# GpSimd's order in the slots of a cross-attention: low half of the probabilities ahead of the split of the context

### Which function is being tuned?

```python
def _L0_xattn_ref(x, context, Wq, Wk, Wv, Wo):
    q = (x @ Wq).reshape(B, L, H, DH).transpose(0, 2, 1, 3)
    k = (context @ Wk).reshape(B, R, H, DH).transpose(0, 2, 1, 3)
    v = (context @ Wv).reshape(B, R, H, DH).transpose(0, 2, 1, 3)
    scores = jnp.einsum('bhld,bhrd->bhlr', q, k) * SCALE
    attn = jax.nn.softmax(scores, axis=-1)
    out = jnp.einsum('bhlr,bhrd->bhld', attn, v)
    out = out.transpose(0, 2, 1, 3).reshape(B, L, INNER)
    return out @ Wo
...
x = x + _L0_xattn_ref(_layernorm(x, axis=-1), ctx_1024, ...)
x = x + _L0_attn_ref(_layernorm(x, axis=-1), ...)
x = x + _L0_ffn_ref(_layernorm(x, axis=-1), ...)
```

### Which lines change?

In GpSimd's slot, the block that makes the low half of the probabilities is moved from behind the splits to in front of them. Nothing else differs: the same instructions, sizes, waits and counts; ScalarE's order is left as it was.

```diff
             def slot(i, u0, c):
+                if weighed(u0):
+                    w = CW[c]
+                    m0, m = NC * (u0 - 1) + c, i * (4 * NC) + (NC * (u0 - 1) + c)
+                    pool.wait_ge(hi_done, m + 1)
+                    pool.tensor_tensor(pT_lo[0:w, m0 % NH_, :], pex[0:w, m0 % NP_, :],
+                                       pT_hi[0:w, m0 % NH_, :].bitcast(F32), ALU.subtract).then_inc(lo_done, 1)
                 if u0 % 2 == 0 and 2 <= u0 < NU and c == 0:
                     split_ctxT(i * 2 + u0 // 2, 3)
                 if u0 % 2 == 0 and u0 < NU and c in (6, 9, 12):
...
                     split_ctx(i * 2 + u0 // 2, c // 2 + 2)
                 if u0 % 2 == 1 and u0 < NU - 1 and c in (3, 6, 9):
                     split_ctxT(i * 2 + (u0 + 1) // 2, c // 3 - 1)
-                if weighed(u0):
-                    w = CW[c]
-                    m0, m = NC * (u0 - 1) + c, i * (4 * NC) + (NC * (u0 - 1) + c)
-                    pool.wait_ge(hi_done, m + 1)
-                    pool.tensor_tensor(pT_lo[0:w, m0 % NH_, :], pex[0:w, m0 % NP_, :],
-                                       pT_hi[0:w, m0 % NH_, :].bitcast(F32), ALU.subtract).then_inc(lo_done, 1)
```

### What did one profiled run look like?

One profiled execution on the slowest core, in us unless ns is written; L12 is line 12 of the kernel. 1 busy time (PEld: TensorE's weight loads), 2 busy tenths in 40 slices (PEclk: granted clock), 3 DMA queues, 4 the chain that ended last, 5 costly groups with the idle time before them and its releaser, 6 DMA issues. The chain is left out here.

```text
span 1616.3 us, 27424 instructions
## 1 busy us (share of the span) xinstructions
PE 1580.8 (98%) x8976; PEld 1269.0 (79%) x8976; DVE 1195.9 (74%) x1729; ACT 995.6 (62%) x1682; POOL 937.6 (58%) x607
## 2 busy tenths in 40 slices
PE   7999999999999999999999999999999999889999
PEld 6787788778777788777877887788778776568888
DVE  4877776777677777777787777777787887875555
ACT  4666666666576666666666666666666666653332
POOL 2756665766566666575565666666666655751120
PEclk9999999999999999999999999999999999999999
DMA  6111110202011111111111111111111100201110
GB/s 224 52 40 43 40 43 11 73 11 72 13 40 34 50 33 50 34 50 35 40 43 40 43 40 43 40 44 40 43 40 43 29 19 14 64 4 57 39 39 26
DMA packets 59609, 70.13 MB, mean 43 GB/s; under 512 B 3776, under 2 KB 58320, under 8 KB 59472
## 3 DMA queue, kind: packets, MB, share of 16 engines
q1 hardware_dynamic: 59472, 68.42, 13.4%
HBM read 67.36 MB, written 1.05 MB: 42 GB/s over the span
## 5 line engine op out<-in xcount | busy, mean ns | idle before, releaser
L308 POOL TENSOR_TENSOR pT_lo<-pex,pT_hi 128x512 fp32r<-128x512 f32 (+1 forms) x416 | 591.2, 1432 | 260.2 <-ACT pT_hi L389 258.7
L383 ACT ACTIVATE sT<-ps_s 128x512 f32<-128x512 f32 (+1 forms) x416 | 247.6, 595 | 441.5 <-DVE smax L530 342.4
L497 DVE TENSOR_TENSOR acc<-acc,pex 128x512 f32<-128x512 f32 (+1 forms) x352 | 367.3, 1043 | 0.2
L530 DVE TENSOR_TENSOR smax<-ps_s,smax 128x512 f32<-128x512 f32 (+1 forms) x352 | 241.6, 686 | 155.1 <-PE ps_s L641 148.7
L641 PE MATMUL ps_s<-qk_hi,ctxT_hi 128*128 128x512 f32 (+1 forms) x832 | 336.9, 405 | 4.6 <-issue 3.3
L655 PE MATMUL ps_o<-pT_hi,ctx_hi 128*128 128x512 f32 (+1 forms) x832 | 333.5, 401 | 3.5 <-POOL pT_lo L308 3.3
L655 PE MATMUL ps_o<-pT_lo,ctx_hi 128*128 128x512 f32 (+1 forms) x832 | 329.4, 396 | 0.0
L641 PE MATMUL ps_s<-qk_lo,ctxT_hi 128*128 128x512 f32 (+1 forms) x832 | 328.9, 395 | 0.0
L641 PE MATMUL ps_s<-qk_hi,ctxT_lo 128*128 128x512 f32 (+1 forms) x832 | 328.5, 395 | 0.0
L655 PE MATMUL ps_o<-pT_hi,ctx_lo 128*128 128x512 f32 (+1 forms) x832 | 326.7, 393 | 0.0
L519 DVE TENSOR_TENSOR pex<-sT,ps_m 128x512 f32<-128x512 f32 (+1 forms) x416 | 279.9, 673 | 9.8 <-PE ps_m L675 5.8
(11 more groups left out here) (173 smaller groups left out, 1788.4 us busy)
## 6 DMA issues: line engine op xcount, KB each, us to landing
ctx_raw<-in_ctx_dram SPq DMA_DIRECT2D x64, 384.0 KB, 3.7
ctxT_raw<-in_ctxT_dram SPq DMA_DIRECT2D x48, 384.0 KB, 4.0
w_raw<-in_experts_dram SPq DMA_DIRECT2D x10, 768.0 KB, 4.7
ctxT_raw<-in_ctxT_dram SPq DMA_DIRECT2D x16, 449.0 KB, 3.5
ctx_raw<-in_ctx_dram SPq DMA_DIRECT2D x16, 65.0 KB
wq<-in_Wq_dram SPq DMA_DIRECT2D x2, 512.0 KB, 5.6
wkT<-in_WkT_dram SPq DMA_DIRECT2D x2, 512.0 KB, 6.6
wv<-in_Wv_dram SPq DMA_DIRECT2D x1, 1024.0 KB, 7.7
```

The costliest lines, as they stand in the source:

```text
L308: pool.tensor_tensor(pT_lo[0:w, m0 % NH_, :], pex[0:w, m0 % NP_, :], pT_hi[0:w, m0 % NH_, :].bitcast(F32), ALU.subtract).then_inc(lo_done, 1)
L383: act.activation(sT[0:w, c, :], ps_s[0:w, BANK[c], :], ACT.Copy).then_inc(s_ready, 1)
L497: dve.tensor_tensor(acc[0:wk, :], q, p, ALU.add).then_inc(acc_done, 1)
L530: dve.tensor_tensor(smax[0:w, :], ps_s[0:w, BANK[c], :], before, ALU.max).then_inc(max_done, 1)
```

### How long did it take before?

| what | us |
|---|---|
| median of 3 runs | 1620.55 (1617.94 to 1622.72) |
| the profiled execution's own time | 1618.12 |
| its span | 1616.3 |
| TensorE busy | 1580.8 (98%) |
| VectorE busy | 1195.9 (74%) |
| ScalarE busy | 995.6 (62%) |
| GpSimd busy | 937.6 (58%) |
| GpSimd, low half of the probabilities (416 of them) | 591.2 |
| GpSimd, splits of ctx (80) and ctxT (64), the large groups | 142.4 and 130.9 |

### What did the forecast say?

TensorE was taken to set the pace in the cross-attention. Low-half waits giving back at most 3.3 us and later splits that fit summed to 0 to -3 us, taken as about -1: 1619.5 us, between 1614 and 1624.

### Did it help?

About level: a run takes 0.43% less time than it did.

The kernel got faster, to 1611.27 us (median of 8 runs, 1608.96 to 1615.87) from 1618.45 (8 runs, 1617.17 to 1622.72): a ratio of 0.9957, 95% interval 0.9945 to 0.9969. That is 7.2 us by the medians. The profiled execution took 1611.14 us with a span of 1609.3, 7.0 less than before, at the same mean granted clock (0.998).

A forecast was written before the change was run, and what follows sets the result against it.

The forecast's parts named there:

- the sum: On TensorE's path, low-half waits given back and later splits together: 0 to -3 us, taken as about -1.
- the low half's waits: TensorE's five waits for GpSimd's low half in the whole kernel: at most 3.3 us, 0.2% of the time, given back.
- nothing waits closely: In a slot with a split, nothing waits closely for the low half, 3 us sooner, or the split, 0.5 us later.
- time gained by GpSimd: In cross-attention, 800 to 1000 us, TensorE is always busy, so GpSimd's gain ends as a longer wait for its next chunk.
- the plain waits: TensorE's waits for GpSimd's low half: 3.3 us in five waits; about -1 us was taken for the path.
- the split a little later: In the slot at 650 us the split ends near 652.7, some 0.5 us later; without idle time before it, 1.3 to 1.7.
- The route to the other side: GpSimd slows VectorE or loads land too late, delaying ScalarE's scores copy: 9 us more, about 1629; slower by over 0.3%: 11%.
- the predicted delay: Next load after a split, read by ScalarE three slots on: delay of 0.5 to 1.7 us fits about 3 us less 0.8.

### Why was the prediction wrong?

The prediction gave 1619.5 us, between 1614 and 1624, with 81% for a change within 0.3% and 8% for faster by over 0.3%. The time is 1611.27, 0.43% faster.

**The main cause of the outcome.** TensorE's queue takes 3.3 to 3.9 us for the branch at the end of the loop over units (a unit is one batch and one group of heads, in 13 slots of one chunk each; the loop's body holds eight), and the loop turns twice. The last thing that TensorE's queue waits for ahead of that branch is one low half of the probabilities, that of chunk 9 in the last unit of the body. In the old order GpSimd split the transposed context first in that slot, so the branch began at 409.20 us and ended at 412.95, after the 9 matmuls already handed over had run out; TensorE stood 1.69 us at this turn and 1.61 at the other and lost 1.95 and 1.87 in all. In the new order the branch began at 405.67, with 17 matmuls still to be started, and was hidden behind them. With the order changed in that one slot alone (three executions of 144 splits) the kernel took 1615.42 us beside 1618.99 and both stalls were gone; with it changed everywhere but there both stalls were back, 1.57 and 1.39 us. With the loop's body cut to four units, and so five turns instead of two, the old order took 1625.86 us and the new one 1612.57. The other part is 2.41 us in unit 1 (changed alone: 1616.27 us beside 1618.99) and 0.84 in unit 31, where TensorE waited for the low half itself.

**Step that failed: the sum held only waits that carry GpSimd's name.** The prediction took 0 to -3 us for the path and said that the low half's waits could give back at most 3.3 us, read from the list of TensorE's waits. In the same list, with the same total, stood two waits of 3.3 us in all put down to "issue", and these were left out of the sum. A wait that the profile can put to no engine still has a cause; here it was the loop's branch, and GpSimd's order decided whether it showed. They gave back 3.8 us of the 7.0.

**Step that failed: "nothing waits closely" was read off the matmuls.** The prediction argued that time gained by GpSimd ends as a longer wait for TensorE's next chunk, since TensorE was busy for all of the stretch from 800 to 1000 us. For its matmuls that is right, and that stretch gained nothing. But TensorE's queue runs ahead of its matmuls, and the wait for a low half ends in the queue. It was 9 matmuls ahead when the branch began in the old order and 17 in the new, and the slow branch made that difference count. The stretch chosen has no turn in it; the turns are at 413 and 751 us.

**Term that was mis-sized: the plain waits.** The guess of about -1 us for them was too small; units 1 and 31 together gave 3.25. Unit 1 gave 2.4 us although its waits that went were listed at 0.45, 0.53 and 0.46: each of these stalls had moved the matmuls behind it by 0.15 to 0.3 us more than the idle time listed, and a shift of 0.33 at 68 us answers to no listed wait. The one wait that went in unit 31 was listed at 0.54 and gave 0.8.

**What held.** The low half came sooner and the split a little later: in the slot at the first turn the split ended at 406.49 after beside 407.68 before, while the work there ran 1.6 us ahead, so 0.4 later against the work; 0.5 was predicted. No matmul waited for a late split. The route to the other side, loads just too late, did not come: ScalarE's waits for a load of the transposed context are three, 5.3 us in all beside 3.1 in three before, all of them in the first 20 us. There was more room than the prediction read from two splits 9.35 us apart. The buffer has two places, so what is loaded into the place of one split is read by ScalarE two splits on, not one: before, the load behind the split at 649.98 was issued at 652.41, landed at 655.89 and was read at 671.89. That the predicted delay fitted was right, by a sum for the wrong split.

### What carries over to other kernels?

A matmul engine that is "98% busy" may hide the cost of its own queue: read the loop's branch in the queue (only the branch of the long loop was slow here; that of a short one is below), and ask what the last wait ahead of it hangs on. Put the instruction that ends this wait ahead of work with slack, at least in the slots where one slow branch must be covered by matmuls already handed over; one slot of the body was worth half of this change. A few waits put down to "issue", all at the same place of a loop's body, were its signature here, and comparing the starts of the same matmuls in two traces shows at once whether a gain is spread or sits at a few points.

### What did the runs show of the hardware?

The taken branch of the loop over units cost TensorE's queue 3.3 to 3.9 us in all 20 cases in the seven traces, and 79 or 83 ns when not taken. It made no difference to it whether the body had about 3,880 profiled instructions of TensorE or about 1,950. On VectorE and ScalarE the branch itself took 0.06 and 0.045 us, but the first instruction of the loop's next turn in the queue (FUSED_REGOPS below) followed 2.7 to 3.1 and 2.4 to 2.8 us later; on GpSimd, whose body is the shortest (282 or 142 instructions), 0.2 us later. These rows are of before, the first instructions of the second turn; the branches began at 746.67 (TensorE), 747.94, 749.75 and 750.41:

```profile
L153 PEldq FUSED_REGOPS  x1: 59/59/59, 750.4 to 750.4; - x1
L153 POOLq FUSED_REGOPS  x1: 78/78/78, 750.6 to 750.6; - x1
L153 DVEq FUSED_REGOPS  x1: 74/74/74, 750.7 to 750.7; - x1
L153 ACTq FUSED_REGOPS  x1: 59/59/59, 752.3 to 752.3; - x1
```

Not every taken branch is slow. The same traces hold a shorter loop, over the experts, whose body has 411 profiled instructions of TensorE. There the three taken branches cost its queue 0.21 to 0.25 us in every trace (the shortest of the four is the one not taken), and the loop's next FUSED_REGOPS followed 0.2 to 0.3 us after the branch on VectorE (90 instructions) and 0.1 us on ScalarE (34). Of before:

```profile
L1396 PEldq COMPARE_BRANCH  x4: 76/217/248, 1506.1 to 1608.0; - x4
```

So of the two loops of this kernel it is the one with the long body whose branch is slow. Which length is the limit, what else may count, and what happens in the queue in that time, was not tried. The Trainium skill has a reason for it: "Branching breaks sequential prefetch." (Runtime: NRT & Kernel Launch, section Instruction fetch mechanics), and a taken branch to a page outside the current window has to fetch it first. The trace agrees in kind: on TensorE the branch of the long loop is slow when taken, 3.3 to 3.9 us, and fast when not, 79 or 83 ns, and that of the short loop is fast even when taken. The Trainium skill's figure of about 108 ns for a compare-and-branch (Advanced Engine Details and Errata, section Control Flow Timing) is near the branch of TensorE that is not taken, 76 to 83 ns; for one that is taken the measurements decide, 0.21 to 0.25 us in the short loop and 3.3 to 3.9 in the long.

Why the branch, once the low half no longer held it, began at 405.67 and not nearer to 404.23 was not tried either, but the traces narrow it down. The queue passed its wait for the low half at 404.61, right behind its wait for ScalarE's copy of the scores, which ended at 404.45, and then took another 1.0 us for the last matmuls and the branch. In the old order it took 0.2 us from the wait at 408.98. The counts are the same throughout the seven traces: at the end of every iteration whose low half of chunk 9 came first, 17 matmuls had not started when the branch began, and 9 in every other. Whether 17 is a limit of the queue was not tested.
